# Moving GpSimd's indirect writes of a group's rows to between the third and the fourth norm's factor, in the main pass of a fused two-layer kernel

**Profiler page.** One profiled execution on the slowest core, in us unless ns is written; L12 is line 12 of the kernel. 1 busy time (PEld: TensorE's weight loads), 2 busy tenths in 40 slices (PEclk: granted clock), 3 DMA queues, 4 the chain that ended last, 5 costly groups with the idle time before them and its releaser, 6 DMA issues.

```text
span 1884.6 us, 31885 instructions
## 1 busy us (share of the span) xinstructions
PE 1787.1 (95%) x11647; PEld 1576.6 (84%) x11647; DVE 1467.6 (78%) x3884; ACT 1067.6 (57%) x1760; POOL 632.8 (34%) x927
## 2 busy tenths in 40 slices
PE   8999999999999999999989999999998799999996
PEld 7888878888888888887868998898987699999996
DVE  7877578899888989888857888489898566666663
ACT  5656735566655566665636664466563355555552
POOL 3212001224343433333452444234545323333233
PEclk9999999999999999999999999999999799999998
DMA  5445242232222211110133441333522222322210
GB/s 180 163 153 168 79 157 61 78 101 97 91 88 84 84 60 60 60 64 32 47 99 128 134 129 58 94 121 114 168 90 78 90 65 86 96 84 81 71 52 18
DMA packets 132756, 177.23 MB, mean 94 GB/s; under 512 B 11502, under 2 KB 115829, under 8 KB 132472
## 3 DMA queue, kind: packets, MB, share of 16 engines
q1 hardware_dynamic: 121848, 160.13, 26.4%
q0 software_dynamic: 10752, 15.06, 2.3%
HBM read 113.52 MB, written 76.51 MB: 101 GB/s over the span
## 4 chain that ended last, share of the span: by engine, by line
PE 70%; DVE 14%; POOL 6%; issue 5%; ACT 3%; DMA 2%; SPq 0%; another core or an unknown queue 0%; POOLq 0%; DVEq 0%; ACTq 0%
PE ps L390 65%; POOL d_p L2657 4%; PE ps L414 3%; DVE bst L1672 2%; DVE xl L1686 1%; DVE xl L1691 1%; POOL smalls L2653 1%; DVE xl L1946 1%; PE ps L706 1%; DVE x2l L1697 1%; PE ps L475 1%; DVE pay L1997 1%; DVE rO L2224 1%; POOL smalls L2652 1%; DMA qc<-in_Wg1T 0%
## 5 line engine op out<-in xcount | busy, mean ns | idle before, releaser
L390 PE MATMUL ps<-wslotA,fh 128*128 128x256 f32 x1776 | 326.3, 284 | 2.0 <-DVE el L1888 2.0
L390 PEld LDWEIGHTS ps<-wslotA,fh 128*128 128x128 f32 x1776 | 280.4, 191 | 7.7 <-DVE el L1888 2.2
L1888 DVE TENSOR_TENSOR fl<-fF,fh 128x512 fp32r<-128x512 f32 x316 | 212.5, 684 | 85.0 <-ACT fF L1242 83.9
L390 PE MATMUL ps<-wslotA,fl 128*128 128x256 f32 x888 | 251.2, 283 | 0.0
L2652 POOL TENSOR_TENSOR smalls<-smalls,powers 128x4 f32<-128x4 f32 x87 | 29.8, 343 | 595.5 <-DVE smalls L1675 595.3
L2657 POOL DMA_INDIRECT d_p<-pay,sut x128 | 158.1, 1235 | 76.3 <-issue 38.3
L390 PE MATMUL ps<-x2h,wslotA 128*128 128x512 f32 x512 | 177.1, 409 | 0.0
L390 PEld LDWEIGHTS ps<-wslotA,fl 128*128 128x128 f32 x888 | 170.0, 191 | 0.0
L1241 ACT ACTIVATE fh<-ps,b1e 128x512 fp32r<-128x512 f32 x126 | 86.9, 690 | 143.0 <-PE ps L390 121.6
L390 PE MATMUL ps<-wslotB,fh 128*128 128x256 f32 x752 | 137.0, 283 | 0.4 <-DVE fl L1888 0.4
L390 PE MATMUL ps<-eh,wslotB 128*128 128x512 f32 x384 | 125.3, 393 | 2.4 <-DVE el L2069 2.4
(11 more groups left out here) (397 smaller groups left out, 4997.3 us busy)
## 6 DMA issues: line engine op xcount, KB each, us to landing
stage<-in_w SPq DMA_DIRECT2D x16, 1024.0 KB
d_p<-blank SPq DMA_DIRECT2D x24, 528.0 KB, 5.3
pay<-d_p SPq DMA_DIRECT2D x24, 528.0 KB
d_x<-df SPq DMA_DIRECT2D x16, 516.0 KB, 3.5
xA<-d_x SPq DMA_DIRECT2D x16, 516.0 KB
xa<-in_x SPq DMA_DIRECT2D x16, 512.0 KB, 4.9
d_h<-hh SPq DMA_DIRECT2D x16, 512.0 KB, 5.4
d_h<-hl SPq DMA_DIRECT2D x16, 512.0 KB, 2.7
```

Source lines behind the costliest of these rows:

```text
L390: return pe.matmul(o, a, b, start=start, stop=stop, skip_group_check=True)
L1888: ve.tensor_tensor(dl[:, half(k)], df_[:, half(k)], f32(dh[:, half(k)]), ALU.subtract).then_inc(S["low"], 1)
```

**Timings so far.**

| | us |
|---|---|
| median of three runs | 1881.32 |
| lowest and highest of them | 1877.03, 1881.60 |
| span of the profiled execution | 1884.6 |
| PE busy | 1787.1 (95%) |
| DVE busy | 1467.6 (78%) |
| ACT busy | 1067.6 (57%) |
| POOL busy | 632.8 (34%) |

**Computes.**

```python
x = x + _layernorm(_L0_attn_ref(_layernorm(x), ...))   # windowed attention, test-time memory, gate, MLP
x = x + _layernorm(_L0_ffn_ref(_layernorm(x), ...))    # top-1 mixture of 8 experts
x = x + _layernorm(_L1_attn_ref(_layernorm(x), ...))   # linear attention
x = x + _layernorm(_L1_ffn_ref(_layernorm(x), ...))    # top-1 mixture of 8 experts
```

```python
x1 = _layernorm(x + attn_out, g1, be1)                 # first norm
...
x2 = _layernorm(x1 + combined, g2, be2)                # second norm
ff = silu(x2 @ W1.T + b1) @ W2.T + b2
return _layernorm(x2 + ff, g3, be3)                    # third norm, and the fourth follows outside
...
top1 = jnp.argmax(logits, axis=-1)
dispatch = dispatch.at[top1, slot].add(tokens * keep[:, None])
```

**Modification.** In GpSimd's loop over the main pass (s from 1 to 13) the call `scatter(0, s - 2)` moves from behind the second norm's factor to ahead of the fourth norm's. It is there for s from 2 to 13, so the writes of groups 0 to 11 move; those of groups 12 to 15, issued behind the loop, stay, and so does everything in the second layer. No other engine's list changes, and no wait is added or dropped.

```diff
             for s in range(1, 14):
                 if s in GROUPS:
                     root(sm(2, s), (S["var3"], s + 1), S["rs3"])
+                if s - 2 in GROUPS:
+                    scatter(0, s - 2)
+                if s in GROUPS:
                     root(sm(3, s), (S["var4"], s + 1), S["rs4"])
                 if s + 2 in GROUPS:
                     root(sm(1, s + 2), (S["var2"], s + 2 + 1), S["rs2"], eps4c)
-                if s - 2 in GROUPS:
-                    scatter(0, s - 2)
                 if s + 3 in GROUPS:
                     root(sm(0, s + 3), (S["var1"], s + 3 + 1), S["rs1"])
                 if s in GROUPS:
```

**After the run.** The edit saved 1.5% of the run time.

| | before | after |
|---|---|---|
| median, us (runs) | 1879.17 (4) | 1852.76 (4) |
| lowest and highest, us | 1876.08, 1881.60 | 1849.42, 1854.12 |
| span of the profiled execution, us | 1884.6 | 1852.4 |

The ratio of the times is 0.985, with a 95% interval from 0.9837 to 0.9864. The forecast was 1852.5 us, so the median came out 0.3 us above it. In two later sessions the pair measured 1882.65 and 1851.09 us (ratio 0.9839, 0.9822 to 0.9855), and 1878.98 and 1852.53 us (0.9852, 0.9837 to 0.9868). The gain is clear of the spread of the runs each time.

The account below looks back on a forecast made before the run. PE bounds the kernel, waiting at L414 on a chain from GpSimd's writes through VectorE. Waits of 19.5 us and clock dips of 10.2 us take the median from 1881.3 to 1851.6, stated as 1852.5 us; 8-in-10 range 1846 to 1870.

Parts of the forecast that it names:

- The chain from the writes to PE: Main pass: GpSimd's writes delay the first norm's factor, VectorE idles 1.92 us, then PE 1.90 us before transposes L414.
- The sum of the waits: PE at L414: ten waits for L1697 go, 17.6 us; the eleventh shrinks by 1.9 us; together 19.5 us.
- The clock: PE in the main pass: five slow stretches behind waits go, 2.03 us each, 10.2 us together.
- The cost of the move: GpSimd ahead of the fourth norm's factor: factor 0.33 us late if writes keep 7.37 us, costing nothing.
- the slack: VectorE's waits for PE, 0.53 us at merged and 0.69 us at L2014, cover 1.22 us of lateness per step.
- the middle case: Writes at the new place: two are through by 804.12, fourth norm's factor 0.95 us late, within the 1.22 us covered.
- The first rival's case: First write held until stats_4th: factor 2.22 us late, 1.0 us stays at L414 in 11 steps; 1862 to 1873, chance 0.19.
- the weak point: How long the writes last at their new place beside VectorE's instructions, which no row showed.
- The rule of the page: GpSimd contends with VectorE's two-SBUF-input instructions; taken strictly, the first write is held and the factor is 2.22 us late.
- the two rivals: First write held, 1862 to 1873, chance 0.19; writes held twice and kernel slower, 1886 to 1896, chance 0.06.
- The median: Whole kernel: 1881.3 us less 29.7 gives 1851.6; 1852.5 said, as 0.02 us spare per step won't always suffice.

Follow-up runs that it names:

- seven powers: Seven idle GpSimd powers (128x4) put at the writes' old place, ahead of the first norm's factor, against the changed kernel: 1895.85 us.
- two powers: Two idle GpSimd powers (128x4) put behind the writes at their new place, against the changed kernel: 1858.47 us.
- five powers: Five idle GpSimd powers (128x4) put behind the writes at their new place, against the changed kernel: 1893.22 us.

**Why the prediction was right.**

- *The chain from the writes to PE.* Right in every link. The waits at L414 follow GpSimd's time between the second and the first norm's factor one to one, from 0.6 us (three writes) over 1.9 us (four) to 2.8 us (seven powers), and they vanish for the three places of the writes that are not in that gap.
- *The sum of the waits.* 19.5 us were forecast, 17.6 - 0.2 + 3.6 - 1.6 = 19.4 us came.
- *The clock.* Right that the slow stretches hang on the waits: five were forecast to go, and none is left up to the last affected transposes. The price of one was too high. The prediction took 43.61 - 41.58 = 2.03 us, but its two stretches are not equal: at full clock and with a wait at the end, steps of 282 products take 42.0 us and those of 280 take 41.58 (with one write moved). Four of the slow ones were of the longer kind, and the fifth, the short last step, took 40.50 against 38.93 us. So one cost 1.6 us, and the five about 8 us, not 10.2. What made up for it was a term that the sum did not have: each of the ten steps that ended in a wait became about 0.15 us shorter, 1.5 us. So 29.7 us forecast and 29.0 us measured at the last transposes agree in part by luck.
- *The cost of the move.* Nothing, as forecast. In the profiled execution this was by room in GpSimd's gap: the writes were 5.4 to 6.7 us long, shorter than the 7.37 us put in, and no factor of a step with moved writes was late. In another execution, in 3 of its 12 steps, it was by the slack: the second write ended 0.94 us behind the start of `stats_4th`, which is the middle case of the prediction (0.95 us late worked out, 1.21 us measured, free of cost). The first rival's case, the first write held until then, occurred in no trace. The choice between the two rested on one passing write, and the prediction called it the weak point.
- *The slack.* 1.22 us was read from one step, and it holds for every second step; the others have up to 1.9 us. With two powers lateness beyond it cost PE about what was beyond it.
- *The rule of the page.* The Trainium skill, "GPSIMD Engine Reference", section "Key points", says that GpSimd contends with VectorE instructions that have two SBUF inputs. The trace agrees in that writes lasted until VectorE came to an instruction with one SBUF input (3.37 us, until 0.94 us behind `stats_4th`'s start; 2.66 us, until 0.93 us behind it). It does not agree with reading the rule strictly: the write at 649.91 started within `low`, ended within `affine_3rd`, and took 1.17 us.
- *Where a step was wrong.* I had the delay of a late fourth factor come to PE at x2's `lows` and L414. The run with five powers shows PE waiting for `merged`, which stands right behind `nmean_4th`, and for ScalarE's normalisation. The forecast did not hang on it, since the delay stayed in the slack; the prices of the two rivals did.
- *The median.* That 1852.5 was met to 0.3 us is luck. The median before, 1881.32 us of three runs, was 1879.17 with the fourth, 2.2 us lower, and the medians differ by 26.4 us where the forecast said 28.8 (31.6 and 26.5 us in the later sessions). The sum was made from one trace, and whether the typical execution of the kernel before has five slow stretches no other trace shows. The profiled spans differ by 32.2 us: 29.0 us at the last affected transposes and 28.6 at the end of the main pass. The rest arose in the linear attention of the second layer, which the change does not touch: the difference is 25.9 us at its start (1207 us before) and 32.3 at its end (1493 us). Why is open.

**What to carry to other kernels.**

Where an engine that makes small factors also issues indirect writes, look at what stands behind the writes in its list. Long instructions with no one waiting for them belong behind every short one that somebody waits for, and any gap that is long enough will do; here three did, alike within the spread of the runs. Before such a move, count the slack of the waiting engine from its own waits for the bottleneck in the same step: it told here, to 0.3 us, what lateness was free, if it was taken step by step; one step does not stand for its neighbours. When a slow stretch is priced, set it against a stretch of the same work at full clock. A wait of the tensor engine can cost more than its length, because the clock may fall behind it: here by 1.6 us.

**What the runs showed of the hardware.**

- Up to the last affected transposes, the lower clock came only behind waits of PE or within them, but not with each. Before the change: with 5 of 9 waits of 1.9 us and with the one of 3.6 us, not with the one of 0.6 us. With the even steps moved: 1 of 5 of 1.9 us. With the seven powers: 6 of 11 of 2.8 to 4.5 us. With one write moved: 0 of 10 of 0.6 us, and the one of 2.4 us. With five powers: 4 of 11 waits for `merged` of 1.1 to 3.3 us. The last wait, of 1.6 us in ten of the executions, had it in two of them. What decides between equal waits is open.
- A slow stretch cost 1.6 us for a step of 42.0 us (43.6 against 42.0 us for 282 products; 43.4 against 41.85 us with the even steps moved). In the run with the seven powers one cost 2.5 us (44.5 us, PEclk 0.94).
- The time of an indirect write of 128 rows varied with VectorE's instructions beside it from 0.97 to 5.30 us, and between executions of one kernel at the same place (four writes: 5.44, 6.72 and 7.99 us). A power on GpSimd, 1.0 us alone, took 1.0 to 1.5 us beside `affine_2nd` and `low` (8.46 us for seven).
